# Graph network layers: root term inside the gather loop, variance by a square pass, feature update by groups of 512 nodes, arrivals by tile

### What is the reference?

```python
for l in range(5):
    xl = h @ W[l] + b[l]
    ee = edge_attr @ We[l] + be[l]
    msg = norm * relu(xl[row] + ee)              # norm = dinv[row] * dinv[col]
    agg = zeros_like(xl).at[col].add(msg)
    conv = agg + relu(xl + root[l]) / deg[:, None]
    mean = conv.mean(axis=0)
    var = conv.var(axis=0)
    hbn = (conv - mean) * rsqrt(var + BN_EPS) * gamma[l] + beta[l]
    if l < 4:
        hbn = relu(hbn)
    h = hbn + h
x = layernorm(x + h)
```

### Which lines change?

- The loop over the layers is written out five times in the program.
- The table has 25 tiles in place of 26 and is multiplied straight from `hT`, without ScalarE's copies; its rows are kept in 13 slots in place of 4. GpSimd waits for the stores itself, and the first indices of a layer are refreshed ahead, in the last round of the layer before.
- The root term leaves the table pass. In each round of 16 gathered tiles TensorE computes it for one tile of nodes directly in the transposed form, into a bank of its own; ScalarE applies the relu, and VectorE multiplies by `dinv` and adds it to `acc`, which GpSimd has set to zero. The ring of banks for the sums has two in place of four.
- Each gather counts its arrival on a semaphore of its own.
- The batch norm multiplies by `dinv` and sums in one pass of VectorE; ScalarE squares with the negative mean as a bias and sums. The affine step and the relu run in seven groups of up to 512 nodes on ScalarE; VectorE adds the even groups to `hT`, GpSimd the odd ones, and the table's tiles of a group start after that.
- In the last layer `x1T` receives `hT` inside the loop, and the last stage works by the same groups; ScalarE does the scaling there.
- The first transfer of a layer's edge attributes is issued before the table's stores.

Lines taken out that stand in the listing above are left out here.

```diff
-        gcn_table = nc.dram_tensor("gcn_table", (NP, D), F32).ap()
+        gcn_table = nc.dram_tensor("gcn_table", (TT * P, D), F32).ap()
...
-                nc.vector.memset(src_idx[:, NT:NT + NC], 0)
                 link(nc.vector.tensor_copy(kc(raw), from_ps(0)))
+                nc.vector.tensor_copy(src_idx[:, NT:NT + NC], src_idx[:, 0:NC])
...
-        cidx_ready, cxg_in = sem("cidx_ready"), [sem(f"cxg_in{g}") for g in range(NG)]
+        cidx_ready, cxg_in = sem("cidx_ready"), [sem(f"cxg_in{c}") for c in range(NC)]
...
         nc.vector.tensor_tensor(b_rows, b_rows, be_rows, ALU.add)
...
+U = 4 * P
+hb = [t[:].rearrange("p s d -> p (s d)").rearrange("p (a n) -> p a n", a=HALVES) for t in (fifths, attr_out, stage)]
+t_rows = bwd_max.rearrange("p (s d) -> p s d", s=SLOTS)
+root_tile = tiles[:, 0, :, :]
+junk = xg[:].rearrange("p c d -> p (c d)")[:, 0:N]
+f_part = ring_c[:].rearrange("p r n -> p (r n)")
+f_st = f_part[:, 0:6 * TT].rearrange("p (t s) -> p t s", t=TT)
+f_mv = f_part[:, 6 * TT:8 * TT].rearrange("p (t s) -> p t s", t=TT)
+f_sds, f_rss, f_shift = (f_part[:, i * TT:i * TT + TT] for i in (8, 9, 10))
+def ucols(j):
+    return slice(j * U, min(N, j * U + U))
+def ulen(j):
+    return ucols(j).stop - ucols(j).start
+def wait_group(eng, l, j):
+    if j % 2 == 0:
+        eng.wait_ge(h_dve, (l - 1) * -(-UG // 2) + j // 2 + 1)
+    else:
+        eng.wait_ge(h_pool, (l - 1) * (UG // 2) + j // 2 + 1)
+def affine(act, l, target_done):
+    for j in range(UG):
+        if j >= 3:
+            target_done(act, l, j - 3)
+        for a in range(HALVES):
+            last = nc.scalar.activation(hb[j % 3][:, a, 0:ulen(j)], acc[:, a, ucols(j)],
+                                        ACT.Relu if l < L else ACT.Identity,
+                                        scale=small[:, 4 * a + 2:4 * a + 3], bias=small[:, 4 * a + 3:4 * a + 4])
+        last.then_inc(bn_norm, 1)
+def slot_stores(l, q):
+    return 16 * (KT + l * -(-(TT - q) // SLOTS))
 with nc.Block() as block:
     @block.sync
     def _(sp):
...
+        def load(l, k):
+            for g in range(NG):
+                n = (l * KT + k) * NG + g
+                sp.wait_ge(c_ee, G * n + G)
+                sp.dma_start(attr_in[:, g, :, :].rearrange("p j e -> p (j e)"),
+                             attr_T[ds((k) * NG + g, 1), :, :].rearrange("k p e -> (k p) e")
+                             ).then_inc(cat_in[g], 16)
+        load(0, 0)
+        for l in range(L):
+            for t in range(TT):
+                sp.wait_ge(t_row, of(l * TT + t))
+                sp.dma_start(gcn_table[t * P:t * P + P, :], t_rows[:, t % SLOTS, :]).then_inc(rows_moved[t % SLOTS], 16)
+            with sp.Fori(1, KT) as k:
+                load(l, k)
+            if l < L - 1:
+                load(l + 1, 0)
+        for t in range(TT):
+            rows = min(P, N - t * P)
+            sp.wait_ge(f_row, t + 1)
+            sp.dma_start(out[t * P:t * P + rows, :], t_rows[0:rows, t % SLOTS, :]).then_inc(rows_moved[t % SLOTS], 16)
+        for q in range(SLOTS):
+            sp.wait_ge(rows_moved[q], slot_stores(L + 1, q))
     @block.gpsimd
     def _(pool):
...
+        for l in range(L):
+            if l == 0:
+                nc.gpsimd.memset(acc[:], 0.0).then_inc(acc_zero, UG)
+            else:
+                for j in range(UG):
+                    pool.wait_ge(bn_norm, (l - 1) * UG + j + 1)
+                    if j % 2:
+                        h = hT[:, :, ucols(j)]
+                        nc.gpsimd.tensor_tensor(h, h, hb[j % 3][:, :, 0:ulen(j)], ALU.add).then_inc(h_pool, 1)
+                    nc.gpsimd.memset(acc[:, :, j * U:min(NP, j * U + U)], 0.0).then_inc(acc_zero, 1)
+            for q in range(SLOTS):
+                pool.wait_ge(rows_moved[q], slot_stores(l + 1, q))
+            with pool.Fori(0, KT) as k:
+                for c in range(NC):
+                    if c % G == 0:
+                        wait_apart(pool, cidx_ready, (l * KT + k) * NG + c // G + 1)
+                    pool.indirect_dma_start(xg[:, c, 0:D], None, gcn_table,
+                                            bass.IndirectOffsetOnAxis(ap=idx[:, c:c + 1], axis=0)
+                                            ).then_inc(cxg_in[c], 16)
+        for j in range(1, UG, 2):
+            pool.wait_ge(bn_norm, (L - 1) * UG + j + 1)
+            h = x1T[:, :, ucols(j)]
+            nc.gpsimd.tensor_tensor(h, h, hb[j % 3][:, :, 0:ulen(j)], ALU.add).then_inc(h_pool, 1)
     @block.tensor
     def _(pe):
...
+        for l in range(L):
+            for t in range(TT):
+                if l > 0 and t % 4 == 0:
+                    wait_group(pe, l, t // 4)
+                pe.wait_ge(t_row, reuse(l * TT + t))
                 for a in range(HALVES):
...
+                    last = nc.tensor.matmul(ps[t % RING][:, 0:D], hT[:, a, t * P:t * P + P],
+                                            W_all[:, HALVES * l + a, :], start=(a == 0), stop=(a == HALVES - 1))
+                last.then_inc(t_mm, 1)
             def edge_term(k, c):
                 n = (l * KT + k) * NC + c
...
+                pe.wait_ge(cat_in[c // G], 16 * (l * KT + k + 1))
+                nc.tensor.matmul(ps[c % RING][:, 0:D], attr_in[:, c // G, c % G, :], We_all[:, l, :],
                                  start=True, stop=True).then_inc(c_ee, 1)
             def sums(k, c):
                 n = (l * KT + k) * NC + c
                 pe.wait_ge(c_msg, of(n))
                 pe.wait_ge(c_acc, reuse(n))
...
+                o = ps[RING + c % 2]
                 for a in range(HALVES):
                     last = nc.tensor.matmul(o[:, a * P:a * P + P], ring_b[:, c % RING, a * P:a * P + P],
                                             S[:, c % RING, :], start=True, stop=True)
                 last.then_inc(c_mm, 1)
...
+            def root(k, c):
+                if c == 2:
+                    pe.wait_ge(r_relu, reuse(l * KT + k))
+                    for o in range(HALVES):
+                        for a in range(HALVES):
+                            last = nc.tensor.matmul(ps[6][:, o * P:o * P + P],
+                                                    W_all[:, HALVES * l + a, o * P:o * P + P],
+                                                    hT[:, a, ds(k * P, P)], start=(a == 0), stop=(a == HALVES - 1))
+                    last.then_inc(r_mm, 1)
+            pe.wait_ge(t_row, of((l + 1) * TT - 1))
+            pipelined(pe, [(3, edge_term), (0, sums), (0, root)])
+        for t in range(TT):
+            if t % 4 == 0:
+                wait_group(pe, L, t // 4)
+            if t >= BANKS:
+                pe.wait_ge(f_row, t - BANKS + 1)
+            for a in range(HALVES):
+                last = nc.tensor.transpose(ps[t % BANKS][:, a * P:a * P + P], x1T[:, a, t * P:t * P + P], ident[:])
+            last.then_inc(f_T, 1)
     @block.scalar
     def _(act):
...
+        for l in range(L):
+            if l > 0:
+                affine(act, l, wait_group)
             def message(k, c):
                 wait_apart(act, c_sum, of((l * KT + k) * NC + c))
                 nc.scalar.activation(ring_b[:, c % RING, :], ring_a[:, c % RING, :], ACT.Relu,
                                      scale=dinv_src[:, ds(k * NC + c, 1)]).then_inc(c_msg, 1)
...
+            def root(k, c):
+                if c == 4:
+                    act.wait_ge(r_mm, of(l * KT + k, 1))
+                    act.wait_ge(r_add, reuse(l * KT + k))
+                    for a in range(HALVES):
+                        last = nc.scalar.activation(root_tile[:, a, :], ps[6][:, a * P:a * P + P], ACT.Relu,
+                                                    bias=root_b[:, 2 * l + a:2 * l + a + 1])
+                    last.then_inc(r_relu, 1)
+            pipelined(act, [(0, message), (0, root)])
             for a in range(HALVES):
...
+                act.wait_ge(bn_mean, HALVES * l + a + 1)
+                nc.scalar.activation(junk, acc[:, a, 0:N], ACT.Square, bias=small[:, 4 * a:4 * a + 1],
+                                     accum_out=mv[:, a, 0:1]).then_inc(bn_square, 1)
+                act.wait_ge(bn_square, HALVES * l + a + 1)
+                nc.scalar.activation(mv[:, a, 1:2], mv[:, a, 0:1], ACT.Sqrt, scale=1.0 / N,
                                      bias=eps[:]).then_inc(bn_sd, 1)
...
+            act.wait_ge(bn_scale, HALVES * (l + 1))
+        affine(act, L, wait_group)
+        for g in range(CG):
+            act.wait_ge(f_var, g + 1)
+            n = min(4, TT - 4 * g)
+            nc.scalar.activation(f_sds[:, 4 * g:4 * g + n], f_mv[:, 4 * g:4 * g + n, 1], ACT.Sqrt,
+                                 bias=eps[:]).then_inc(f_sd, 1)
+            act.wait_ge(f_rs, g + 1)
+            for t in range(4 * g, 4 * g + n):
+                act.wait_ge(rows_moved[t % SLOTS], slot_stores(L, t % SLOTS) + 16 * (t // SLOTS))
+                nc.scalar.activation(t_rows[:, t % SLOTS, :], ps[t % BANKS][:, 0:D], ACT.Identity,
```

(150 more changed lines are left out.)

125 lines of the change are left out of this document (15 added, 110 removed).

### What did one profiled run look like?

One profiled execution on the slowest core, in us unless ns is written; L12 is line 12 of the kernel. 1 busy time (PEld: TensorE's weight loads), 2 busy tenths in 40 slices (PEclk: granted clock), 3 DMA queues, 4 the chain that ended last, 5 costly groups with the idle time before them and its releaser, 6 DMA issues. The chain is left out here.

```text
span 4341.2 us, 106325 instructions
## 1 busy us (share of the span) xinstructions
PE 3300.4 (76%) x21755; PEld 2649.1 (61%) x21755; DVE 3067.6 (71%) x10262; ACT 1840.1 (42%) x4408; POOL 2910.8 (67%) x3005
## 2 busy tenths in 40 slices
PE   5899994888887777767777767777677777677775
PEld 4898883555556666546666556566566666565663
DVE  3666667777776777776777777777767777777777
ACT  3344443555544443434344344344434334443433
POOL 1777764777753777746777737777367777377774
PEclk8899997999988999989999989999899999899997
DMA  5677663666652555535555535555355554355552
GB/s 153 209 208 208 205 176 102 190 194 196 193 162 74 155 156 154 155 100 153 155 156 155 152 99 156 155 156 154 95 156 155 156 155 143 106 156 155 156 154 88
DMA packets 387496, 668.04 MB, mean 154 GB/s; under 512 B 73118, under 2 KB 213228, under 8 KB 387321
## 3 DMA queue, kind: packets, MB, share of 16 engines
q0 software_dynamic: 140960, 385.28, 30.4%
q1 hardware_dynamic: 230681, 254.24, 19.3%
q10 hardware_dynamic: 15808, 28.06, 1.7%
HBM read 609.56 MB, written 57.74 MB: 154 GB/s over the span
## 5 line engine op out<-in xcount | busy, mean ns | idle before, releaser
L210 POOL DMA_INDIRECT xg<-gcn_table,idx x2080 | 2001.0, 962 | 931.0 <-issue 492.4
L1074 PE MATMUL ps<-S,ring_b 128*128 128x128 f32 x8320 | 1350.0, 285 | 638.3 <-ACT ring_b L1105 633.1
L1074 PEld LDWEIGHTS ps<-S,ring_b 128*128 128x128 f32 x8320 | 1137.3, 191 | 1052.7 <-ACT ring_b L1105 511.2
L1105 ACT ACTIVATE ring_b<-ring_a,dinv_src 128x256 f32<-128x256 f32 x2080 | 1057.4, 508 | 1617.8 <-DVE ring_a L1151 1617.6
L1151 DVE TENSOR_TENSOR ring_a<-ps,xg 128x256 f32<-128x256 f32 x2080 | 874.5, 420 | 614.0 <-DMA xg<-gcn_table,idx 569.5
L1064 PE MATMUL ps<-conv,attr_in 128*128 x4160 | 1254.6, 384 | 15.1 <-DMA attr_in<-attr_T 15.1
L1167 DVE TENSOR_TENSOR acc<-acc,ps 128x256 f32 x2080 | 862.8, 415 | 157.4 <-PE ps L1074 157.0
L1064 PEld LDWEIGHTS ps<-conv,attr_in 128*128 128x128 f32 x4160 | 640.6, 194 | 18.6 <-issue 16.2
L1147 DVE TENSOR_SCALAR S<-iota_f,dst_rel 128x128 f32<-128x128 f32 x2080 | 631.5, 304 | 0.3 <-issue 0.2
L210 POOL DMA_INDIRECT xg<-xl_table,idx x416 | 435.9, 1048 | 171.6 <-issue 112.5
L210 POOL DMA_INDIRECT xg<-x_l_rows,idx x416 | 400.9, 964 | 168.6 <-issue 113.7
(11 more groups left out here) (183 smaller groups left out, 3100.5 us busy)
## 6 DMA issues: line engine op xcount, KB each, us to landing
attr_in<-attr_T SPq DMA_DIRECT2D x520, 256.0 KB
acc<-xr_table SPq DMA_DIRECT2D x416, 128.0 KB
xg<-gcn_table,idx POOLq DMA_INDIRECT x2080
attr_T<-attr_out ACTq DMA_DIRECT2D x104, 256.0 KB
attr_in<-in_edge_attr SPq DMA_DIRECT2D x78, 256.0 KB
gcn_table<-stage SPq DMA_DIRECT2D x130, 128.0 KB, 1.7
xg<-x_l_rows,idx POOLq DMA_INDIRECT x416
xg<-xl_table,idx POOLq DMA_INDIRECT x416
```

The lines of the kernel that those rows point to most:

```text
L210: pool.indirect_dma_start(xg[:, c, 0:width], None, table, bass.IndirectOffsetOnAxis(ap=idx[:, c:c + 1], axis=0)).then_inc(arrived[g], 16)
L1074: last = nc.tensor.matmul(o[:, a * P:a * P + P], ring_b[:, c % RING, a * P:a * P + P], S[:, c % RING, :], start=True, stop=True)
L1105: nc.scalar.activation(ring_b[:, c % RING, :], ring_a[:, c % RING, :], ACT.Relu, scale=dinv_src[:, ds(k * NC + c, 1)]).then_inc(c_msg, 1)
```

### What were the times without the change?

| what | value |
|---|---|
| time, median of 3 | 4349.87 us (4342.58 to 4352.1) |
| span of the profiled execution | 4341.2 us |
| PE busy | 3300.4 us (76%) |
| DVE (VectorE) busy | 3067.6 us (71%) |
| POOL (GpSimd) busy | 2910.8 us (67%) |
| ACT (ScalarE) busy | 1840.1 us (42%) |
| VectorE's three operations on a gathered tile, mean | 420, 415 and 304 ns |

### What was predicted before the run?

GpSimd's gathers, one each 1.26 us, were taken to pace the layers. Savings of 70 us in four gaps, about 8 in the first table and 24 in the last stage, about 102 in all, gave 4247 us, range 4210 to 4290.

### Did it help?

Run time went down by 2.4%.

The kernel after takes 4238.42 us (median; 4233.19 to 4241.58), the kernel before, on the same chip, 4346.23 us: a ratio of 0.9757, 95% interval 0.9738 to 0.9775; the medians are 108 us apart. The profiled executions have spans of 4341.2 and 4231.4 us, 109.8 us apart.

What follows compares the result with a forecast made beforehand.

Steps and rivals of the forecast that it cites:

- GpSimd sets the pace of the loop, and the root term fits under it: Gather loop: GpSimd issues a gather each 1.26 us; the root term's two VectorE passes of 0.42 us a round fit under.
- The slower case: Gather loop: VectorE waits in order for the root term, 1 us more in each of 130 rounds, near 4380 us; slower 0.06.
- The gap falls to some 47 us, 70 us in all: Between layers: the stretch without gathers, 64.35 us, becomes some 47 us, 17 to 18 less, 70 us in four gaps.
- the drain: Start of the gap: the last tile drains alone, about 5 us after the last gather.
- the batch norm: In the gap: two passes over acc and two squares, overlapped, take about 12 us with the small operations.
- the first group: In the gap, after the batch norm: the first group of 512 adds 2.3 us.
- the table: In the gap: at TensorE's pace, 25 tiles at an estimated 0.86 us plus some 2 us, 23 to 24 us.
- the last store: End of the gap: the table's last store brings the gap to some 47 us; no size of its own was given.
- The table's 2 us for a low clock: In the gap's table: some 2 us are added while TensorE's clock is low.
- The first layer's table saves about 8 us: Table ahead of the first layer's gathers: about 8 us saved.
- The last stage saves 24 us: Last stage: GpSimd's chain of 16.2 + 35.7 us falls to about 28 with work on three engines, 24 saved.
- The loop's pace stays: Gather loops: the pace stays at one gather each 1.26 us, 416 a layer, about 525 us.

### Why was the prediction right in total, and where three of its terms were not?

The main cause of the gain: between the layers GpSimd has no gather to issue, and this stretch fell from 64.4 to 47.1 us on average (257.7 and 188.2 us in the four), 69.5 of the 109.8 us between the profiled spans. Two runs show its two largest parts, the batch norm and the table. With the statistics instructions put back for the variance, the kernel after took 4268.3 us in place of 4238.4, and the four gaps were 21.9 us longer. With the root term left out, the kernel before took 4313.8 us against 4348.5 on the same chip, by the ratio about 31 us less, of which 19.0 us lie in the four gaps. The update by groups, about 2 us of a gap, was not taken out by itself.

- *GpSimd sets the pace of the loop, and the root term fits under it.* Right. In the kernel after no gather waits longer for VectorE than 0.3 us, the time that its issue takes anyway. VectorE's 1.14 us of busy spans a tile overlap, and what it needed was near the 0.86 us a tile at which, in the kernel before, it worked off waiting rows. The slower case, in which in-order waits for the root term cost 1 us a round, did not come: its wait was 0.19 us a round, off the path.
- *The gap falls to some 47 us, 70 us in all.* Right: 46.4 to 47.8 us, 69.5 in all. Term by term in the second gap: the drain (the last tile's work after the last gather) about 5 us, measured 6.1; the batch norm about 12, measured 11.2; the first group 2.3, measured 2.8; the table 23 to 24, measured 24.45 us of matmul, and 23.75 in the three other gaps; the last store, which the sum leaves some 4 us, measured 3.3 from the last matmul to the next gather. The table's 2 us for a low clock are in this: after 14.6 us without work TensorE ran its first 3.6 us at a granted clock of 0.50 (1.2 GHz), and the 25 tiles took 2.2 to 2.9 us more than 25 times 0.86. The errors of the terms are near 1 us each and cancel in part. With the arrivals counted in groups again the drain was 8.0 us and the four gaps 10.5 us longer.
- *The first layer's table saves about 8 us.* This term was too large: the stretch from the last copy ahead of the layers to the first gather became 3.6 us shorter, from 33.1 to 29.4. GpSimd's fill of the whole `acc` held VectorE's index copies, and with them the first four rows of the table, until 5.7 us after the table's start, and TensorE, out of free banks, waited 2.1 us of that. After this wait its mean granted clock was 0.69 for 5.5 us, so part of them at the lower of its two levels (1.2 and 2.4 GHz); in two other kernels with the same code there it stayed at 1.00 after the same wait, and the stretch took 27.8 us. What decides between the two is open. The 6.3 us ahead of the first gather hold another 2.7 us that lie before the layers and are no more than executions differ by there.
- *The last stage saves 24 us.* This step failed: it counted earlier stages to the last one. I read GpSimd's chain in the last stage as 16.2 us busy plus 35.7 idle, but 34.9 of that idle are one wait ahead of its first addition, from the last gather through the batch norm and the update:

```profile
4303.04 7.64 DVE L1204 SCALAR_TENSOR_TENSOR hT<-acc,floor_l,hT 128x3125 f32<-128x3125 f32 x8
...
4311.32 13.47 POOL L1233 TENSOR_TENSOR fifths<-hT,x1T 128x256 f32 x21 [34.85 <-POOLq L1014]
```

  These are the timeline's lines of the kernel before: its last stage, from 4311.3 us to the end at 4341.2, took 30 us, not 52. From the update (before) or the affine step (after) to the end are 38.1 and 38.8 us: nothing was won there. The 8.8 us at the end are 6.8 of the fifth layer's batch norm (17.92 to 11.16) and 2.7 of its drain, less those 0.7. The new last stage is held up because ScalarE's scaling of four tiles waits for VectorE's statistics of the next four, whose transposes wait for the banks that the scaling frees; with the scales computed ahead of those statistics a group took 2.56 us in place of 3.86 and the stretch 32.4 us.
- *The loop's pace stays.* This failed the other way: the loops became 25.3 us shorter. The gathers of layers 2 to 5 took 947 to 950 ns on average in place of 962. It was not the even arrivals (with groups of four back they stayed at 947 to 951 ns) and not the written-out loop (the kernel before with it stayed at 962 to 963). The kernel before with idle additions and fills by GpSimd ahead of layers 2 to 5 had loops of 521.4 to 522.0 us there and 526.7 in the layer without them, and took 0.9974 of the time (0.9965 to 0.9984). So about 20 of the 25 us come from GpSimd's new work between the layers. The rest goes with fewer long gathers: 183 of 980 ns or more before, 61 after, and 95 with the arrivals in groups of four again; why they are fewer was not shown.

The total of 102 us against 108 measured thus holds 15 us too much at the end and 4 us too much in the first table, and misses 25 us in the loops; that it came out so near is partly chance. The part that was argued from rows of its own stretch, the gap, stands by itself.

### What carries over to other kernels?

When one engine issues work at a steady pace, look for what it does not issue: here 69.5 of the 109.8 us lay in the stretch between loops, and the root term that was moved from there into the loop cost nothing, because the pacing engine waited no longer than before. The idle time in a group's row ends at its first instruction but may begin stages earlier; find that wait in the timeline before you count it to the stage. In a stage that passes groups around several engines, compute what frees the next buffer before the statistics of the next group; here that was worth 6.4 us. And when a total comes out right, compare it term by term all the same: here two errors of 15 and 25 us hid behind it.

### What did the runs show of the hardware that I had not expected?

The length of a gather depends on what GpSimd computed before it. After the layer norm's last multiplication with a broadcast operand, gathers of 128 rows took a median of 957 ns through all five layers of the kernel before; after plain additions and fills, needed or idle, the median was 946 ns in each layer that had them ahead. A fill alone did not do it: in the first layer of the kernel after a fill of 128x6656 lies between, and the median stayed at 957 ns. Which property of the additions does it, and whether they do it without the fills, is open.

GpSimd's work can hold up VectorE's. The timeline of the kernel after, in the first layer, then between layers 2 and 3, and then in the last stage:

```profile
1349.66 5.65 POOL L1079 MEMSET acc<- 128x6656 f32 x1 [7.86 <-POOLq L884]
1349.70 5.66 DVE L219 COPY idx<-src_idx 128x4 int32<-128x4 int32 x4 [8.93 <-PEq L884]
...
2490.08 1.22 DVE L1210 TENSOR_TENSOR hT<-hT,fifths 128x1024 f32<-128x1024 f32 x1 [1.58 <-ACT fifths L1039]
2490.11 0.95 POOL L1086 MEMSET acc<- 128x1024 f32 x1 [18.84 <-ACT fifths L1039]
...
2491.54 2.35 POOL L1085 TENSOR_TENSOR hT<-hT,attr_out 128x1024 f32<-128x1024 f32 x1 [0.48 <-ACT attr_out L1039]
...
2492.91 2.07 DVE L1210 TENSOR_TENSOR hT<-hT,stage 128x1024 f32<-128x1024 f32 x1 [1.60 <-ACT stage L1039]
...
4194.21 1.23 DVE L1210 TENSOR_TENSOR x1T<-x1T,fifths 128x1024 f32<-128x1024 f32 x1 [1.66 <-ACT fifths L1039]
...
4195.60 2.19 POOL L1100 TENSOR_TENSOR x1T<-x1T,attr_out 128x1024 f32<-128x1024 f32 x1 [20.09 <-ACT attr_out L1039]
```

Four index copies of 128x4, some 0.2 us each in the loop, were held until a fill of 5.65 us by GpSimd ended. VectorE's addition of 1,024 columns took 1.23 us with GpSimd idle, 1.22 us beside a fill, but 2.07 us beside an addition of GpSimd. By the ends this was a wait and not slower work: GpSimd's addition ended at 2493.89 and VectorE's at 2494.98, and all ten of VectorE's additions of this size that began while one of GpSimd's ran ended 1.08 us after it.

The Trainium skill (GPSIMD Engine Reference, section 8, Key points) says that GpSimd shares its SBUF interfaces with VectorE and that they contend when VectorE runs in a two-port mode or reads two SBUF inputs. The trace agrees where both engines add, 2.07 us against 1.23 alone. Beside GpSimd's fill the same addition, also with two SBUF inputs, showed no contention (1.22 us), and in which mode the index copies ran no row shows.
